# Layer 1's key projection placed in layer 0's routing stage, and the combination of layer 0's experts done on VectorE alone

## The chip, the cores and the metric

The kernel runs on one core of a Trainium2 chip. The metric is device time in microseconds (us), the median of three runs. Five engines work from queues of their own: TensorE (PE in the profile, PEld its weight loads), VectorE (DVE), ScalarE (ACT), GpSimd (POOL) and SyncE (SP, which issues nearly all transfers). They meet only through semaphores: a `wait_ge` on one engine holds everything that is queued behind it on that engine.

## What is computed

Two layers on 2048 tokens of width 256, each a cross attention over 1601 context rows and a mixture of eight experts. The change lies between layer 0's routing and layer 1's attention. Of the reference it touches these lines:

```python
# layer 0, mixture of experts: two experts per token, then combine, normalise, residual
out = jnp.einsum('ted,te->td', y, combine)
out = _ln(out + xf, ln_g, ln_b)                 # xf is the normalised x; x = x + out
...
# layer 1, attention: 16 heads of 16
q = (x1 @ wq.T).reshape(b, n, HEADS, HEAD_DIM).transpose(0, 2, 1, 3)   # x1 = _layernorm(x)
k = (x2 @ wk.T).reshape(b, m, HEADS, HEAD_DIM).transpose(0, 2, 1, 3)   # x2 = the context
v = (x2 @ wv.T).reshape(b, m, HEADS, HEAD_DIM).transpose(0, 2, 1, 3)
```

Layer 1's keys and values depend on the context alone, so nothing of layer 0 is needed for them. Its queries need the whole of layer 0.

## The kernel before

The kernel is a row of stages, each a block that ends when all its engines have come to its end. The four that matter:

- **route0** (function at L1431). For each of 16 token tiles TensorE projects the attention's output (bank OUT), VectorE adds the residual and takes the moments, GpSimd makes the root (`pow`, L1521), VectorE normalises, TensorE turns the tile and projects the router's logits. In groups of four tiles VectorE picks two experts and, after a counting matmul (L1682, L1683, bank POS), works out slots (`slots`, up to L1601). GpSimd then sends each token's row to two slots of `xbuf0` by indirect transfers (`send`, L1517): eight per group, 32 in all. Its queue is in program order, and the block ends after the last send has landed.
- **experts0** (L1686). 40 tiles of 128 rows in a loop. SP loads rows from `xbuf0` (L1738): `load(0)` and `load(1)` first, and `load(i + 4)` when tile i + 2 has been turned. TensorE's order in step i is: turn tile i + 2 (L1845), first matmul of tile i + 1 (L1853), turn the hidden rows of tile i, second matmul of tile i - 1. So the loaded rows of tile 2 stand ahead of everything in step 0.
- **combine0** (L1884). SP loads the expert outputs in four groups (`got`, L1930), `wk1`, `ctxT`, gain, shift, `wv1`, three more groups, `wq1`. VectorE runs a written order: `join(q)` (two scaled sums, L2025 and L2028, then moments), `low` of some projection units, `finish(q - 1)` (L2037 to L2041, then moments), `normalize(q - 2)`. TensorE projects keys in eight units, values in 13 tiles, then turns and projects queries in eight units, over a ring of four banks. ScalarE rounds each unit to float16 (`hi`, L1985), VectorE takes the rest (`lo`, L2052), and SP stores both, three transfers a unit (L1953), to `k1` and `q1` in memory. GpSimd sets all of `vS` to one (L1966), adds the shift to x (L1973, 128x1024 each) and makes roots (L1964).
- **attention1** (L2178). SP loads `q1` and `k1` (L2266, L2267); the first maxima of the scores can start when the first of them have landed.

The order around combine0 that the change replaces:

```python
            for q in range(GROUPS + 3):
                if q < GROUPS:
                    join(q)
                for u in range(max(q - 1, 0) * AT_ONCE, min(q * AT_ONCE, KU)):
                    low(u)
                if 1 <= q <= GROUPS:
                    finish(q - 1)
                if 2 <= q < GROUPS + 2:
                    normalize(q - 2)
```

Of the kernel before, what the change touches and what calls it, by code (L numbers as in the profile page):

```python
# [110 lines left out]
def build(nc, args, out):  # L111
    ctx = ExitStack()
    with ctx:
# [54 lines left out]
        with ExitStack() as layer0:  # L168
# [16 lines left out]
            stage(attention0, c, d, psum, carve(area, packed.spare), packed.bias, whole, n_act, av)  # L185
        with ExitStack() as layers:
            xy = sb(layers, "x_and_y", [P, NT, D + ROW0], F32)
            x1, y = xy[:, :, 0:D], xy[:, :, D:]
            wgt = sb(layers, "wgt0", [P, 2, NT], F32)
            with ExitStack() as scope:  # L190
# [8 lines left out]
                stage(route0, a, c, d, psum, av, x1, y, wts, wgt, tile_expert, tile_row, expert_f)  # L199
                stage(experts0, c, d, psum, wts, tile_expert, tile_row, expert_f)  # L200

            ctxT, rest = big[:, 0:KD * SK], big[:, KD * SK:]
            vS, spare = rest[:, 0:KT * H * 2 * DK1], rest[:, KT * H * 2 * DK1:]
            clear_semaphores()
# [3 lines left out]
            with ExitStack() as scope:  # L208
                q2 = [sb(scope, f"q2_{b}", [P, S], F16) for b in range(BUFS)]
                k2 = [sb(scope, f"k2_{b}", [P, SK], F16) for b in range(BUFS)]  # L210
                stage(combine0, a, c, d, psum, x1, y, wgt, q2, k2, xn, ctxT.rearrange("p (k s) -> p k s", k=KD),
                      vS.rearrange("p (t h e) -> p t h e", t=KT, h=H), spare)
                stage(attention1, a, d, c, psum, q2, k2, vS.rearrange("p (t e) -> p t e", t=KT), av1, xy, r1)
# [1207 lines left out]

def layernorm_tile(V, st, src, stats, mv, var, var_ready):
# [8 lines left out]
def route0(nc, sem, sb, a, c, d, psum, av, x1, y, wts, wgt, tile_expert, tile_row, expert_f):  # L1431
# [25 lines left out]
    past, moved = (av[:, i * n:(i + 1) * n].rearrange("p (t e) -> p t e", e=E) for i in range(2))  # L1457
    fills = av[:, 2 * n:2 * n + E * NT].rearrange("p (e t) -> p e t", e=E)
# [17 lines left out]
    x_loaded = [sem(f"x_loaded4_{q}") for q in range(GROUPS)]  # L1476
    OUT, TURN, POS, COLS = 0, 3, 6, 7
    LOGIT = (5, COLS)
# [9 lines left out]
    with nc.Block() as block:  # L1488
        @block.sync
        def _(sp):  # L1490
# [11 lines left out]
            sp.dma_start(wts.b2[:], a["b2_0"].rearrange("e n -> (e n)").unsqueeze(0).broadcast_to([P, E * D])).then_inc(wts.loaded, DMA)  # L1502
            sp.wait_ge(wts.loaded, 4 * DMA)

        @block.gpsimd
        def _(pool):
# [5 lines left out]
            def send(q):  # L1512

                pool.wait_ge(slot_ready, q + 1)
# [15 lines left out]
        def _(act):  # L1530
# [7 lines left out]
            for t in range(NT + AHEAD + GATES):  # L1538
# [6 lines left out]
                if ended(t, GATES):  # L1545
                    exp((t - GATES) // Q)

        @block.vector
        def _(dve):
# [89 lines left out]
            slot_tiles()  # L1639

        @block.tensor
        def _(pe):
# [3 lines left out]
            pe.wait_ge(wo_loaded, DMA)  # L1646
            for t in range(NT + PLACES + 1):
# [16 lines left out]
                if 0 <= s < NT:  # L1664
# [10 lines left out]
                    mm.then_inc(logit_done, 1)  # L1675
                if ended(t, PLACES):
# [9 lines left out]
def experts0(nc, sem, sb, c, d, psum, wts, tile_expert, tile_row, expert_f):  # L1686
# [46 lines left out]
    with nc.Block() as block:  # L1733
        @block.sync
        def _(sp):
# [5 lines left out]
            load(1, 1)  # L1741

# [14 lines left out]
            for i in range(N - 5, N + 2):  # L1757
                partial(i)

# [124 lines left out]
def combine0(nc, sem, sb, a, c, d, psum, x, y, wgt, q2, k2, xn, ctxT, vS, spare):  # L1884

# [3 lines left out]
    gain, shift = sb("ln_g_b", [P, D], F32), sb("ln_b_b", [P, D], F32)  # L1889
    w = {n: sb(n, [P, KD, D], F32) for n in ("wq1", "wk1", "wv1")}  # L1890
    RING = 4
    n = RING * CHUNK // 2
    hi, lo = (spare[:, i * n:(i + 1) * n].bitcast(F16).rearrange("p (u s) -> p u s", u=RING) for i in range(2))
# [6 lines left out]
    rstd = [sb(f"rstd6_{i}", [P, NT], F32) for i in range(2)]  # L1900
    Q = CHUNK // P
    GROUPS = NC
    SPLIT, VALUE, TURN = 0, 4, 6
    k_blocks = [(b, min(CHUNK, SK - b)) for b in range(0, SK, CHUNK)]
# [950 lines left out]
```

## Time and profile before

| | us |
|---|---|
| median of three runs | 1682.12 (1680.18 to 1685.11) |
| the profiled execution, whole | 1680.37 |
| its span in the trace | 1678.6 |
| route0, from its first transfer to that of experts0 | 486.4 to 599.3 |
| experts0, to its last send | 599.3 to 793.7 |
| combine0, first transfer to that of attention1 | 800.1 to 889.0 |

The page names PE as the busiest engine (87% of the span), then DVE (67%), ACT (54%) and POOL (28%). These are averages over stages with different limits. Over combine0 PE is busy for little more than half of the time and DVE for some 70%, so the stage has to be read from its own waits. Times in the rows below are counted from the start of the span. A stretch of the timeline shows when a group of instructions started, how long it lasted, its engine, line, operation and tiles, and in brackets how long the engine had been idle and what released it.

### The profile page before, as it was taken

To read this page: it belongs to the slowest core of one execution; us is meant where nothing else is said; L and a number is where in the kernel's file an instruction comes from. 1 tells how busy PE (TensorE), PEld (TensorE's weight loads), DVE (VectorE), ACT (ScalarE), POOL (GpSimd) and SP (SyncE) were. 2 spreads that over 40 slices of the span, in tenths; PEclk is the share of its full clock that TensorE was granted. 3 is DMA by queue.
4 is the path that set the end of the run, shared out by engine and by line. 5 is a ranking of instruction groups with operands and counts; after the bars stand their busy time and mean duration, and the time that the engine had idled before them with its cause. 6 is when DMAs were issued, how large, how long until landed. Compare 5 with 4: busy or idle time off the path is not lost. (4 is left out here: it accounts for less than half of the span.)

```text
span 1678.6 us, 30366 instructions
## 1 busy us (share of the span) xinstructions
PE 1464.1 (87%) x9956; PEld 720.4 (43%) x9957; DVE 1133.0 (67%) x2659; ACT 907.7 (54%) x1897; POOL 462.6 (28%) x402
## 2 busy tenths in 40 slices
PE   7986999999979459997464999999999999839998
PEld 3433444444448336665230233333333334527776
DVE  8615777777735546665687999999999993611111
ACT  4543777777720023332120699999999997212221
POOL 7632666665622623333412000000000000221111
PEclk9987999999989779999685799999999999859999
DMA  6354222227336211110522000010000000523441
GB/s 213 107 189 148 87 87 87 87 87 214 79 127 236 73 56 57 55 52 25 194 79 60 14 26 14 14 26 13 15 25 14 25 2 2 187 94 120 136 143 48
DMA packets 104938, 139.18 MB, mean 83 GB/s; under 512 B 16976, under 2 KB 83415, under 8 KB 104415
## 3 DMA queue, kind: packets, MB, share of 16 engines
q1 hardware_dynamic: 98398, 123.58, 23.6%
q0 software_dynamic: 6400, 13.83, 2.4%
q8 instruction: 78, 1.28, 0.3%
q14 instruction: 62, 0.50, 0.1%
HBM read 81.42 MB, written 60.47 MB: 85 GB/s over the span
## 5 line engine op out<-in xcount | busy, mean ns | idle before, releaser
L2300 ACT ACTIVATE prob<-psum 128x512 f32<-128x512 f32 (+1 forms) x832 | 445.8, 595 | 93.6 <-PE psum L2424 81.6
L2338 DVE TENSOR_REDUCE mx<-psum 128x2 f32<-128x802 f32 x512 | 470.3, 987 | 20.4 <-PE psum L2408 19.5
L2438 PE MATMUL psum<-prob,big 128*32 128x256 f32 (+1 forms) x3328 | 266.3, 392 | 4.6 <-ACT accs L2294 4.6
L901 POOL TENSOR_SCALAR attention_room<-attention_room 128x416 f32<-128x416 f32 x128 | 200.2, 1564 | 172.9 <-DVE attention_room L935 172.9
L2408 PE MATMUL psum<-k,q 48*128 48x401 f16 x1024 | 183.9, 355 | 29.6 <-DVE mx L2338 15.4
L944 DVE CUSTOM_DVE_ANT_0 mask_area<-psum,mask_area 128x416 f32<-128x416 f32 x256 | 140.6, 587 | 52.0 <-PE psum L984 52.0
L911 ACT ACTIVATE attention_room<-mask_area,attention_room 128x416 f32<-128x416 f32 x256 | 162.1, 636 | 22.4 <-DVE attention_room L944 22.4
L2424 PE MATMUL psum<-q,k 49*128 49x512 f16 (+1 forms) x832 | 167.2, 387 | 0.0
L2381 POOL TENSOR_TENSOR rstd<-var,mhalf 128x1 f32<-128x1 f32 x8 | 5.1, 638 | 525.7 <-DVE var L1428 525.7
L969 PE MATMUL psum<-mask_area,attention_room 128*64 128x512 f32 (+1 forms) x512 | 137.4, 616 | 1.0 <-DVE big L929 1.0
L920 ACT COPY mask_area<-psum 128x512 f32<-128x512 f32 (+1 forms) x128 | 95.4, 746 | 68.5 <-PE psum L1001 61.9
L2408 PEld LDWEIGHTS psum<-k,q 48*128 48x128 f16 x1024 | 49.7, 93 | 172.3 <-DVE mx L2338 134.1
L1787 ACT ACTIVATE hidT<-psum,cols 128x128 f32<-128x128 f32 x160 | 60.3, 457 | 116.7 <-PE psum L1861 116.7
L2438 PEld LDWEIGHTS psum<-prob,big 128*32 128x32 f32 (+1 forms) x3328 | 65.8, 108 | 119.3 <-issue 72.2
L2756 ACT ACTIVATE hidT<-psum,cols 128x384 f32<-128x384 f32 x64 | 37.2, 581 | 130.5 <-PE psum L2807 130.5
L984 PE MATMUL psum<-attention_room 64*128 64x416 f16 x768 | 91.3, 345 | 11.3 <-DMA attention_room<-kl_d 11.1
L2424 PEld LDWEIGHTS psum<-q,k 49*128 49x128 f16 (+1 forms) x832 | 55.7, 95 | 82.8 <-ACT prob L2300 66.3
L2807 PE MATMUL psum<-rowsT,big 128*128 128x384 f32 x256 | 85.7, 494 | 0.7 <-DVE rowsT L2769 0.7
L2818 PE MATMUL psum<-big,hidT 128*128 128x256 f32 x384 | 84.2, 379 | 0.0
L1869 PE MATMUL psum<-w,hidT 128*128 x320 | 78.5, 389 | 6.2 <-issue 6.1
L984 PEld LDWEIGHTS psum<-attention_room 64*128 64x128 f16 x768 | 27.5, 95 | 121.8 <-DVE attention_room L944 93.5
L1853 PE MATMUL psum<-w,rowsT 128*128 x160 | 78.3, 612 | 0.9 <-issue 0.6
(278 smaller groups left out, 2099.6 us busy)
## 6 DMA issues: line engine op xcount, KB each, us to landing
xbuf_d<-zeros SPq DMA_DIRECT2D x8, 2064.0 KB, 10.4
big<-in_w SPq DMA_DIRECT2D x16, 1024.0 KB, 9.3
w<-in_w SPq DMA_DIRECT2D x2, 4096.0 KB, 23.6
xbuf_d<-zeros SPq DMA_DIRECT2D x1, 6168.0 KB, 32.1
rows<-xbuf_d SPq DMA_DIRECT2D x8, 771.0 KB, 4.9
rows<-xbuf_d SPq DMA_DIRECT2D x40, 129.0 KB, 2.1
k<-k_d SPq DMA_DIRECT2D x32, 150.1 KB, 3.1
qh_d<-high SPq DMA_DIRECT2D x32, 128.0 KB, 1.8
```

The costliest lines, as they stand in the source:

```text
L901: nc.gpsimd.tensor_scalar(prob[u % TLAG][:, 0, :], prob[u % TLAG][:, 0, :], recip[:, u % TLAG, 0:1], None, ALU.mult).then_inc(pool_scaled, 1)
L911: nc.scalar.activation(prob[u % TLAG][:, h, :], masked[u % SLAG][:, h, :], ACT.Exp, scale=-1.0, bias=low[:, u % SLAG, h:h + 1], accum_out= ...
L920: nc.scalar.copy(turned[k % 2][:, some, i * P:(i + 1) * P], turns[:, some, :]).then_inc(act_copied, 1)
L944: V.tensor_tensor_reduce(masked[n % SLAG][:, h, :], psum[:, SCORE + n % 2 * G0 + h, 0:PACKED_KEYS], bias[:, t, 0:PACKED_KEYS], -DK0 ** -0. ...
L969: mm = T.matmul(psum[dims, ACC, :], v[g % 3][keys, blk, dims], turned[k % 2][keys, at, :], start=(blk == 0), stop=(blk == BLK - 1))
L984: mm = T.matmul(psum[:, SCORE + n % 2 * G0 + h, 0:PACKED_KEYS], a[rows, cols], b[rows, :], start=first, stop=last)
L2300: nc.scalar.activation(prob[0:n_keys, i % NP, :], psum[0:n_keys, SCORE + i % SCORE_PLACES, :], ACT.Exp, scale=DK1 ** -0.5).then_inc(exp_do ...
L2338: V.tensor_reduce(out, psum[:, place(n):place(n) + G0, 0:MAX_BLOCK], AX.X, ALU.max).then_inc(max_free, 1)
L2408: mm = T.matmul(psum[:, place(n) + h, 0:MAX_BLOCK], q2[k % BUFS][rows, q0:q0 + P], k2[k % BUFS][rows, k0:k0 + MAX_BLOCK], start=True, stop ...
L2424: T.matmul(psum[0:n_keys, SCORE + i % SCORE_PLACES, :], k2[k % BUFS][rows, t * P:t * P + n_keys], q2[k % BUFS][rows, q0:q0 + CHUNK], start ...
L2438: mm = T.matmul(psum[s * VW:(s + 1) * VW, ACC, cols], vS[0:n_keys, t, h * VW:(h + 1) * VW], prob[0:n_keys, (n * SUB + s) % NP, cols], star ...
L2807: mm = T.matmul(psum[:, HID + f % 2, 0:CAP1], wts.w1[b][:, k, f * P:(f + 1) * P], rowsT[b][:, k, :], start=(k == 0), stop=(k == KD - 1))
```

## The change

Four parts, as the diff has them:

1. **Keys in route0.** SP loads `wk1`, `ctxT`, `wv1`, `wq1`, gain and shift into parts of `big` after the last output projection. TensorE projects the eight key units there, each into a bank of its own: two before the last counting matmul, six after it. ScalarE and VectorE split them into `hi` and `lo` at the end of their queues. GpSimd sets the ones of `vS` (13 x 16 x 16 elements per partition) ahead of its last eight sends. The scratch of `slot_tiles` moves to the other end of `av`.
2. **Stores of the keys in experts0.** SP issues six transfers of 128 x 1601 float16 behind `load(0)` and `load(1)` and ahead of the other loads.
3. **combine0.** Key units, their loads and stores are gone. VectorE adds the shift to x at the start. Per group it runs join, moments, (got - mean) * gain, * rstd + x, moments, without leaving a group, and for q >= 2 the `lo` of group q - 2. ScalarE normalises groups 0 to 2 (bias `lift`, from two small GpSimd operations), VectorE the last one. SP stores `hi` before it waits for `lo`.
4. `clear_semaphores()`, with its barrier, moves from before combine0 to before route0.

```diff
@@ build @@
             stage(attention0, c, d, psum, carve(area, packed.spare), packed.bias, whole, n_act, av)
+        clear_semaphores()
...
-            clear_semaphores()
@@ route0, sync @@
+            sp.wait_ge(out_done, NT)
+            sp.dma_start(kv1.wk, a["wkT"].rearrange("(k p) n -> p k n", p=P)).then_inc(ctx_loaded, DMA)
+            for k in range(KD):
+                sp.dma_start(kv1.ctxT[:, k, :], a["ctxT"][k * P:(k + 1) * P, :]).then_inc(ctx_loaded, DMA)
+            sp.dma_start(kv1.wv, a["wvT"].rearrange("(k p) n -> p k n", p=P)).then_inc(more_loaded, DMA)
...
 (route0, gpsimd, in send(q))
+                if q == GROUPS - 1:
+                    pool.wait_ge(out_done, NT)
+                    nc.gpsimd.memset(kv1.vS[:, :, :, DK1:], 1.0).then_inc(ones_set, 1)
                 pool.wait_ge(slot_ready, q + 1)
@@ route0, scalar and vector, at the end of their queues @@
+            for u, (m, b0, n) in enumerate(K_UNITS):
+                act.wait_ge(k_done, u + 1)
+                nc.scalar.copy(kv1.hi[:, m, b0:b0 + n], psum[:, K_BANKS[u], 0:n]).then_inc(k_hi_ready, 1)
...
+            for u, (m, b0, n) in enumerate(K_UNITS):
+                dve.wait_ge(k_hi_ready, u + 1)
+                V.tensor_tensor(kv1.lo[:, m, b0:b0 + n], psum[:, K_BANKS[u], 0:n], kv1.hi[:, m, b0:b0 + n], ALU.subtract).then_inc(k_lo_ready, 1)
@@ route0, tensor @@
+                if t in K_EARLY:
+                    keys1(K_EARLY[t])
...
+            for u in range(len(K_EARLY), len(K_UNITS)):
+                keys1(u)
@@ experts0, sync @@
             load(0, 0)
             load(1, 1)
+            for m in range(KD):
+                heads = slice(m * H // KD, (m + 1) * H // KD)
+                for i, part in enumerate((kv1.hi, kv1.hi, kv1.lo)):
+                    sp.dma_start(d.k1[heads, i * DK1:(i + 1) * DK1, :], part[:, m, :]).then_inc(kv1.k_stored, DMA)
...
+            sp.wait_ge(kv1.k_stored, KD * 3 * DMA)
@@ combine0, sync @@
-                for i, part in enumerate((hi, lo, hi) if is_q else (hi, hi, lo)):
-                    sp.dma_start(dst[heads, i * DK1:(i + 1) * DK1, b0:b0 + n], part[:, u % RING, 0:n]).then_inc(stored[u % RING], DMA)
+                for ready, part, places in ((hi_ready, hi, (0, 2)), (lo_ready, lo, (1,))):
+                    sp.wait_ge(ready, u + 1)
+                    for i in places:
+                        sp.dma_start(d.q1[heads, i * DK1:(i + 1) * DK1, ch * CHUNK:(ch + 1) * CHUNK], part[:, u % RING, :]).then_inc(stored[u % RING], DMA)
@@ combine0, gpsimd @@
-            nc.gpsimd.memset(vS[:], 1.0).then_inc(v_init, 1)
-                    nc.gpsimd.tensor_tensor(x[:, tiles(q), :], x[:, tiles(q), :], shift[:].unsqueeze(1).broadcast_to([P, Q, D]), ALU.add).then_inc(shift_added, 1)
+            for q in range(GROUPS):
+                root(0, q)
+                root(1, q)
+                if q < GROUPS - 1:
+                    pool.wait_ge(rstd_ready[1], q + 1)
+                    nc.gpsimd.tensor_tensor(lift[:, tiles(q)], mv[1][:, tiles(q), 0], rstd[1][:, tiles(q)], ALU.mult).then_inc(lifted, 1)
+                    pool.wait_ge(lifted, q + 1)
+                    nc.gpsimd.tensor_scalar(lift[:, tiles(q)], lift[:, tiles(q)], -1.0, None, ALU.mult).then_inc(lift_ready, 1)
@@ combine0, scalar @@
+                if ch < NC - 1:
+                    act.wait_ge(lift_ready, ch + 1)
+                    for t in range(ch * Q, (ch + 1) * Q):
+                        nc.scalar.activation(xn[:, t, :], x[:, t, :], ACT.Identity, bias=lift[:, t:t + 1], scale=rstd[1][:, t:t + 1]).then_inc(xn_ready, 1)
@@ combine0, vector; join, finish and normalize are gone @@
+            for q in range(GROUPS):
+                st(V.tensor_tensor(x[:, tiles(q), :], x[:, tiles(q), :], kv1.shift.unsqueeze(1).broadcast_to([P, Q, D]), ALU.add))
+            for q in range(GROUPS):
+                dve.wait_ge(got_loaded[q], DMA)
+                each(q, lambda t: V.scalar_tensor_tensor(got[:, t, 0:D], got[:, t, 0:D], wgt[:, 0, t:t + 1], y[:, t, 0:D], ALU.mult, ALU.add))
+                each(q, lambda t: V.scalar_tensor_tensor(got[:, t, 0:D], got[:, t, D:2 * D], wgt[:, 1, t:t + 1], got[:, t, 0:D], ALU.mult, ALU.add))
                 moments(0, q, got)
+                each(q, lambda t: V.scalar_tensor_tensor(got[:, t, 0:D], got[:, t, 0:D], mv[0][:, t, 0:1], kv1.gain, ALU.subtract, ALU.mult))
                 dve.wait_ge(rstd_ready[0], q + 1)
+                each(q, lambda t: V.scalar_tensor_tensor(x[:, t, :], got[:, t, 0:D], rstd[0][:, t:t + 1], x[:, t, :], ALU.mult, ALU.add))
                 moments(1, q, x)
+                if q >= 2:
+                    lows(q - 2)
+            dve.wait_ge(rstd_ready[1], GROUPS)
+            for t in range((GROUPS - 1) * Q, NT):
+                V.tensor_scalar(xn[:, t, :], x[:, t, :], mv[1][:, t, 0:1], rstd[1][:, t:t + 1], ALU.subtract, ALU.mult).then_inc(xn_last, 1)
+            lows(GROUPS - 2)
+            lows(GROUPS - 1)
```

## Rows read from the trace of the kernel before

**Rows 1.** Busy time by stretch: stretch, us, each engine's busy us (instructions), PEclk, DMA share, GB/s.

```profile
800.00:888.90 88.90, 49.15 (x148) 27.33 (x148) 63.36 (x160) 17.51 (x37) 27.63 (x16) 0.79 0.44 141
888.90:936.00 47.10, 26.06 (x104) 5.54 (x105) 41.31 (x48) 5.19 (x9) 8.71 (x5) 0.50 0.18 41
```

**Rows 2.** Timeline of route0's tail: start, us, engine, line, operation, [idle before, releaser].

```profile
570.23 1.00 PE L1674 MATMUL psum<-gate,yT 128*128 128x8 f32 x4
...
573.73 1.02 POOL L1517 DMA_INDIRECT xbuf_d<-x_and_y,slot  x1 [5.28 <-DVE slot L1601]
...
580.21 0.17 DVE L1601 CAST slot<-slot_f 128x8 int32<-128x8 f32 x1
...
592.96 0.96 POOL L1517 DMA_INDIRECT xbuf_d<-x_and_y,slot  x1 [0.30 <-issue]
...
599.32 15.95 SPq L1738 DMA_DIRECT2D rows<-xbuf_d  x6
```

**Rows 3.** Timeline of the first 20 us of combine0.

```profile
800.08 5.64 POOL L1966 MEMSET big<- 128x6656 f32 x1 [6.40 <-POOLq L123]
...
805.67 1.67 DVE L2025 SCALAR_TENSOR_TENSOR got<-got,wgt,x_and_y 128x256 f32<-128x256 f32 x4 [13.81 <-DMA got<-ybuf_d]
...
810.64 7.51 PE L2076 MATMUL psum<-big,wk 128*128 128x512 f32 x16 [19.36 <-DMA big<-in_ctxT]
...
817.12 2.16 POOL L1973 TENSOR_TENSOR x_and_y<-x_and_y,ln_b_b 128x1024 f32<-128x1024 f32 x1
...
817.38 3.37 DVE L2025 SCALAR_TENSOR_TENSOR got<-got,wgt,x_and_y 128x256 f32<-128x256 f32 x4 [6.27 <-DMA got<-ybuf_d]
```

**Rows 4.** Timeline of combine0: end of one `finish` on VectorE.

```profile
843.95 1.23 DVE L2041 TENSOR_TENSOR x_and_y<-got,x_and_y 128x1024 f32<-128x1024 f32 x1
845.21 1.41 DVE L2014 BATCH_NORM_STATS2 stats<-x_and_y 128x6 f32<-128x256 f32 x4
846.64 0.38 DVE L2017 BATCH_NORM_AGGREGATE mv<-stats 128x2 f32<-128x6 f32 x4
847.06 0.17 DVE L2019 TENSOR_SCALAR var<-mv 128x4 f32<-128x4 f32 x1
```

**Rows 5.** Timeline of combine0: a root on GpSimd beside scaled sums on VectorE.

```profile
832.21 1.67 DVE L2025 SCALAR_TENSOR_TENSOR got<-got,wgt,x_and_y 128x256 f32<-128x256 f32 x4
832.38 1.17 POOL L1964 TENSOR_TENSOR rstd<-var,mhalf 128x4 f32<-128x4 f32 x1 [6.76 <-DVE var L2019]
```

**Rows 6.** Timeline of combine0's end: turn and `lo` of group 2, stores, attention1's first load.

```profile
871.34 1.10 PE L2085 MATMUL psum<-ident,attended_v 128*128 128x128 f32 x8 [0.49 <-DVE attended_v L2047]
...
871.96 13.75 SPq L1953 DMA_DIRECT2D q_d<-big  x18
...
877.57 0.69 DVE L2052 TENSOR_TENSOR big<-psum,big 128x512 f16<-128x512 f32 x1 [1.03 <-ACT big L1985]
...
888.97 0.35 SPq L2266 DMA_DIRECT2D q<-q_d  x1
```

**Rows 7.** Timeline of the first steps of experts0.

```profile
603.46 3.17 PE L1853 MATMUL psum<-w,rowsT 128*128 x4 [0.24 <-issue]
...
603.62 0.33 SPq L1738 DMA_DIRECT2D rows<-xbuf_d  x1
...
606.58 0.21 PEld L1845 LDWEIGHTS psum<-ident,rows 128*128 128x128 f32 x2 [0.91 <-DMA rows<-xbuf_d]
...
607.34 1.98 PE L1853 MATMUL psum<-w,rowsT 128*128 x4 [0.32 <-issue]
```

**Rows 8.** Transfers issued: tiles, queue, count, KB each, median us to landing.

```profile
rows<-xbuf_d SPq DMA_DIRECT2D x40, 129.0 KB, 2.1
...
xbuf_d<-zeros SPq DMA_DIRECT2D x1, 129.0 KB, 14.5
```

**Rows 9.** Busy time by stretch, columns as in rows 1: key stores, then slots being zeroed.

```profile
844.00:846.00 2.00, 2.00 (x11) 1.61 (x10) 1.97 (x4) 1.02 (x3) 0.00 (x0) 1.00 0.51 162
...
397.00:401.00 4.00, 4.00 (x27) 1.62 (x27) 3.14 (x12) 3.42 (x9) 1.86 (x2) 1.00 1.10 330
```

More of the change, by code:

```diff
@@ L1646, in _, with keys1 @@
             pe.wait_ge(wo_loaded, DMA)
+            def keys1(u):
+                m, b0, n = K_UNITS[u]
+                if u == 0:
+                    pe.wait_ge(x1_ready, NT)
+                    pe.wait_ge(ctx_loaded, 3 * DMA)
+                if K_BANKS[u] == TURN:
+                    pe.wait_ge(yT_ready, NT)
+                if K_BANKS[u] == LOGIT[0]:
+                    pe.wait_ge(shifted, GROUPS)
+                if K_BANKS[u] == POS:
+                    pe.wait_ge(slot_ready, GROUPS)
+                for k in range(KD):
+                    mm = T.matmul(psum[:, K_BANKS[u], 0:n], kv1.wk[:, k, m * P:(m + 1) * P], kv1.ctxT[:, k, b0:b0 + n], start=(k == 0), stop=(k == KD - 1))
+                mm.then_inc(k_done, 1)
             for t in range(NT + PLACES + 1):
@@ L1881, with combine0 @@
 Q1_ROWS = 3 * DK1
-def combine0(nc, sem, sb, a, c, d, psum, x, y, wgt, q2, k2, xn, ctxT, vS, spare):
+def combine0(nc, sem, sb, c, d, psum, x, y, wgt, k2, xn, kv1):
     got = sb("got6", [P, NT, 2 * D], F32)
-    gain, shift = sb("ln_g_b", [P, D], F32), sb("ln_b_b", [P, D], F32)
-    w = {n: sb(n, [P, KD, D], F32) for n in ("wq1", "wk1", "wv1")}
     RING = 4
     n = RING * CHUNK // 2
+    spare = kv1.spare
     hi, lo = (spare[:, i * n:(i + 1) * n].bitcast(F16).rearrange("p (u s) -> p u s", u=RING) for i in range(2))
@@ L2019, in moments, with each @@
                 V.tensor_scalar(var[i][:, tiles(q)], mv[i][:, tiles(q), 1], EPS, None, ALU.add).then_inc(var_ready[i], 1)
-            def join(q):
-                dve.wait_ge(got_loaded[q], DMA)
-                for t in range(q * Q, (q + 1) * Q):
-                    st(V.scalar_tensor_tensor(got[:, t, 0:D], got[:, t, 0:D], wgt[:, 0, t:t + 1], y[:, t, 0:D], ALU.mult, ALU.add))
-                st.wait()
-                for t in range(q * Q, (q + 1) * Q):
-                    st(V.scalar_tensor_tensor(got[:, t, 0:D], got[:, t, D:2 * D], wgt[:, 1, t:t + 1], got[:, t, 0:D], ALU.mult, ALU.add))
-                st.wait()
+            def each(q, one):
+                for t in range(q * Q, (q + 1) * Q):
+                    st(one(t))
+                st.wait()
@@ L2069, in _ @@
             T = nc.tensor
-            def project(u, wt, src):
-                is_q, m, b0, n = units[u]
-                if u >= RING:
-                    pe.wait_ge(lo_ready, u - RING + 1)
+            for t in range(KT):
+                r = key_rows(t)
+                if t >= 2:
+                    pe.wait_ge(v_ready, t - 1)
                 for k in range(KD):
-                    mm = T.matmul(psum[:, SPLIT + u % RING, 0:n], wt[:, k, m * P:(m + 1) * P], src[:, k, 0:n], start=(k == 0), stop=(k == KD - 1))
-                mm.then_inc(split_done, 1)
-            def turn(ch):
-                pe.wait_ge(xn_ready, Q * (ch + 1))
+                    mm = T.matmul(psum[0:r, VALUE + t % 2, 0:D], kv1.ctxT[:, k, t * P:t * P + r], kv1.wv[:, k, :], start=(k == 0), stop=(k == KD - 1))
+                mm.then_inc(v_done, 1)
+            for ch in range(NC):
+                if ch < NC - 1:
+                    pe.wait_ge(xn_ready, Q * (ch + 1))
+                else:
+                    pe.wait_ge(xn_last, Q)
                 for k in range(KD):
```

166 lines of the change are left out of this document (56 added, 110 removed).

## The prediction, made blind

> **What bounds the kernel now.** The page ranks engines over the whole span; the change lies in three stages, so I read busy time by stretch first. In combine0 (800.0 to 888.9) nobody is full: DVE 63.36 us of 88.9, PE 49.15 [rows 1]. So waits decide there, and I went on to the timeline of its start, middle and end. VectorE idles 13.81 us for the first expert outputs and 6.27 us more for the second group, which stands on the queue behind `ctxT` and the weights; TensorE waits 19.36 us for `ctxT` [rows 3]. From 805.67 on VectorE is the spine: its order mixes joins, finishes and twelve-odd `lo` operations, and group 3's rows are normalised late. After the last `lo` come the stores (the last 18 issues run from 871.96 to 885.71) and 3.26 us later attention1 loads [rows 6]. In route0 the last limit is GpSimd: from 573.73 to 593.92 sixteen sends, 1.27 us apart, and nothing else is late; experts0 begins 5.4 us after the last [rows 2]. In the first steps of experts0 it is the load of tile 2's rows [rows 7].
>
> **The change part by part.** All in the time of the profiled execution, 1680.37 us.
>
> *combine0.* The first `got` is still SP's first transfer, so VectorE still starts joining at about 805.67. Ahead of that it adds the shift to x: four operations of 1.23 us [rows 4], 4.9 us, in the idle 13.81 us [rows 3]; if that cover were gone they would cost up to 4.9. The other groups of `got` have nothing ahead of them any more, so the 6.27 us wait goes. A group is now: four sets of four scaled sums at 1.67 + 0.03 us [rows 3], two sets of moments at 1.43 + 0.42 + 0.17 us by the starts in [rows 4]. That is 6.80 + 4.04 = 10.84 us; four groups 43.4. The root is wanted one set of sums (1.67 us) after the variance; it took 1.17 us beside sums [rows 5], so it hides, barely. In the order lie four `lo` of 0.69 us [rows 6], 2.8 us, two of them before group 3 ends. Group 3's second variance is ready at 805.67 + 43.4 + 1.4 = 850.5; root and hops 1.5 us, four normalisations at most 1.67 us (as dear as a sum): 853.6. The two `lo` of group 1 hide in the wait for the root. From the start of turning to the end of the second `lo` group 2 took 871.34 to 878.26, 6.9 us [rows 6]: the last `lo` ends at about 860.5. SP has stored `hi` already and issues one or two transfers of some 0.7 us: 861.8. With the 3.26 us to attention1's load: 865.0 against 888.97 [rows 6]. **Gain 24.0 us.** If TensorE runs at its lower clock in the last group (a unit 3.2 instead of 1.9 us, [rows 3, 7]), about 2 us less; if SP's order brings nothing, 1 less. Values are projected from the start, beside the joins: 13 copies on ScalarE, done before the first `lift` at about 820. The `lift` way (root, two small GpSimd operations, four ScalarE passes, turn, projection) may take some 16 us a group; VectorE looks for its result 21 us after the variance, so no wait there. The dropped stores and loads of keys cost nothing here: they lay beside VectorE.
>
> *route0's tail.* GpSimd's queue gets the ones of `vS` in front of its last eight sends, and this queue is the limit. 13 x 16 x 16 = 3328 elements, at the 5.64 us per 6656 of the old memset [rows 3]: 2.8 us; the pieces of 16 are strided, so up to the whole 5.6 us. I take **+2.9**, as the elements are counted. Nothing hides it. The key units hide: loads are issued from about 560 and land before TensorE is free at 571.2; a unit costs 1.9 us (7.51 for four, [rows 3]) to 3.2 us (four matmuls at the lower clock, [rows 7]), eight units 15 to 25.6, plus ScalarE and VectorE on the last 1.4 us: 588 to 598.5. GpSimd now ends at 596.8 and its rows must land. Price 0, at worst +1.7. Two early units delay the last counting matmul by at most 1 us; the slots came at 580.4 [rows 2] and are wanted at 586.7. SP's new wait has only its own loads behind it.
>
> *experts0.* Six stores of 128 x 1601 x 2 bytes, 2.46 MB, stand on SP's queue ahead of `load(2)`. SP's time is small: six issues at 0.7 us end near 604.4, and `load(2)` was issued at 603.62 anyway [rows 7]. The bytes matter. Rows of 129 KB land after 2.1 us, but the one write of 129 KB that stood behind larger writes on the same queue took 14.5 [rows 8], so the queue serves in order. The key stores moved 162 GB/s at a DMA share of 0.51, a full queue of zeros 330 [rows 9]; I take 325, as the stores now come back to back: 7.6 us from about 602 on. `load(2)` lands at 609.8 instead of 606.5, where TensorE waited for it already [rows 7]. That is 3.3 us, and in the idle time TensorE may fall to its lower clock, where the first L1853 took 3.17 instead of 1.98 us [rows 7]: 0.5 taken of 1.2. **+3.8.** Ends: 0 (the transfers share), and 162 GB/s: 15.2 us, so 10.7 + 1.2 = 11.9. A delay here isn't made up, as each tile waits for the one before.
>
> *The clearing of semaphores* moves from one gap to another: 0, give or take 0.5.
>
> **Sum:** -24.0 + 2.9 + 3.8 = -17.3, so 1663.1 on the profiled execution. That lies 1.75 us under the median 1682.12, so the median comes to 1664.8; I say 1665. About 5 us (0.3%) is what a measurement of this kernel can tell from no change: faster means under 1677.
>
> **A rule that speaks against the order.** VectorE was slowed by GpSimd's additions: four sums took 3.37 us instead of 1.67 when one ran beside them [rows 3]. Beside a root the four sums kept their 1.67 us, and the root took 1.17 [rows 5]; so roots get no price in the sum. The Trainium skill, page "SBUF — State Buffer", section "SBUF: two separate sides", says that a VectorE operation with two SBUF inputs and a GpSimd operation that reads SBUF exclude each other for a whole instruction. The additions agree with that; the root row does not show it.
>
> **Rivals.**
> - *Roots block VectorE* (as that rule would have it). Nearly all of VectorE's work in combine0 now has two SBUF inputs. Eight roots at 1.17 us would cost 9.4: gain 14.6, time 1682.1 - 14.6 + 6.7 = 1674. For: the additions. Against: [rows 5]. Chance 0.06.
> - *The stores hold nothing back.* If rows overtake the stores, experts0 costs 0: 1661. For: the short loads never needed much of the DMA. Against: the 14.5 us of [rows 8]. Chance 0.14.
> - *The stores flow at 162 GB/s*: +11.9 instead of 3.8: 1673. For: [rows 9] shows it for exactly these stores. Against: SP's issue was their limit then. Chance 0.10.
> - *Slower: the stores hold experts0 for longer than combine0 gains.* The place is step 0 of experts0. With 24.0 - 2.9 = 21.1 us to lose, the queue would have to drain at 606.5 + 21.1 = 627.6, 25.6 us after 602, that is under 96 GB/s; at 80 GB/s (30.7 us) the time is 1687.3. For: rows of 3202 bytes start at odd places in memory. Against: the old key stores had the same rows and did 162. Chance 0.04.
> - *The chain in combine0 doesn't shorten*, because another engine (ScalarE with `lift`, or the turn at lower clock) becomes the spine: half the gain, 12 us, gives 1677, no change that could be told. For: three engines per group where VectorE did it alone. Against: 5 us of slack per group. Chance 0.06.
>
> **How the numbers follow.** The forecast has 0.60: 1665, its own ends 1662 to 1670 (memset at 5.6, keys late by 1.7, TensorE at its lower clock in the last group). The range takes in rivals one to three: 1658 to 1674, with 2 us of scatter below. Faster 0.90 (forecast and rivals one to three), same 0.06, slower 0.04.
>
> **What would show it.** In combine0 of the changed kernel VectorE should go from about 805 (from the span's first `got`) to the last `lo` in 55 us with no idle time over 2 us, and attention1's first load should come 65 us after combine0's first, where it was 88.9. GpSimd should show a memset of about 2.8 us ahead of its last eight sends, and the step from the first of the sixteen to experts0's first load 2.9 us more. The second L1845 wait on TensorE in experts0 should be about 4 us and end on rows loaded. I am wrong if roots stretch VectorE's sums, if the tail ends on TensorE, or if the rows land behind the stores by more than 5 us.

## The result, and the profile after

The changed kernel takes 1675.61 us (median of 6 runs, 1673.22 to 1678.02) beside 1682.88 for the kernel before on the same chip: ratio 0.9954, 95% interval 0.9939 to 0.9969. The interval stays below 1, so the kernel is faster, but by 7.3 us where 17.3 were forecast, and the time lies 1.6 us above the range. The profiled execution took 1673.22 us, its span 1671.5 (before: 1680.37 and 1678.6).

Stages are counted between SP's first transfers of each, as in the forecast:

| stage, us | before | after | difference | forecast |
|---|---|---|---|---|
| route0, first transfer to experts0's first load | 112.86 | 116.15 | +3.3 | +2.9 |
| experts0, first load to combine0's first | 200.76 | 210.59 | +9.8 | +3.8 |
| combine0, first load to attention1's first | 88.89 | 66.63 | -22.3 | -24.0 |
| start of route0 | 486.46 | 488.67 | +2.2 | 0 |
| all that follows | | | -0.2 | 0 |

combine0 does what was forecast, experts0 does not. The clearing of semaphores hides in two rows: of the 2.2 us at the start of route0 1.2 are its new place (the rest is drift in attention0), and the gap between experts0's last send and combine0's first transfer fell from 6.4 to 4.9. So the loop of experts0 alone, to its last send, grew by 9.8 + 1.5 = 11.3 us.

**combine0.** The stretch of the changed kernel that answers to the first line of [rows 1], with the same columns, then its timeline: start, first group, second group, end.

```profile
815.40:882.00 66.60, 41.14 (x116) 24.36 (x116) 52.64 (x152) 20.09 (x41) 15.67 (x17) 0.78 0.33 111
```

```profile
815.40 4.18 POOL L1997 MEMSET k<- 128x1601 f16 x3 [4.94 <-POOLq L1786]
...
815.41 3.99 SPq L1979 DMA_DIRECT2D got<-ybuf_d  x4
...
815.44 4.63 DVE L2056 TENSOR_TENSOR x_and_y<-x_and_y,big 128x1024 f32<-128x1024 f32 x4 [6.80 <-PEq L1786]
...
822.53 1.67 DVE L2059 SCALAR_TENSOR_TENSOR got<-got,wgt,x_and_y 128x256 f32<-128x256 f32 x4 [2.45 <-DMA got<-ybuf_d]
...
827.87 1.67 DVE L2062 SCALAR_TENSOR_TENSOR got<-got,mv,big 128x256 f32<-128x256 f32 x4
828.05 1.21 POOL L1994 TENSOR_TENSOR rstd<-var,mhalf 128x4 f32<-128x4 f32 x1 [8.47 <-DVE var L2043]
...
833.22 1.67 DVE L2059 SCALAR_TENSOR_TENSOR got<-got,wgt,x_and_y 128x256 f32<-128x256 f32 x4
...
835.53 2.08 ACT L2017 ACTIVATE attended_v<-x_and_y,lift,rstd 128x256 f32<-128x256 f32 x4 [5.36 <-POOL lift L2005]
...
871.44 6.75 SPq L1986 DMA_DIRECT2D q_d<-big  x9
...
873.64 0.69 DVE L2053 TENSOR_TENSOR big<-psum,big 128x512 f16<-128x512 f32 x1 [3.38 <-ACT big L2028]
...
875.36 0.69 DVE L2053 TENSOR_TENSOR big<-psum,big 128x512 f16<-128x512 f32 x1 [1.03 <-ACT big L2028]
882.04 0.35 SPq L2262 DMA_DIRECT2D q<-q_d  x1
```

The shift is added in the wait for the first outputs. One group takes 833.22 - 822.53 = 10.69 us (10.84 forecast), and the scaled sums keep 1.67 us beside a root. VectorE idles once for more than 2 us, 3.38 us for ScalarE's `hi` of the last group; that wait was in the sum, as part of the 6.9 us of a group's turn, though the list of signs left it out. The last `lo` ends at 876.05.

**Tail of route0**, timeline, in place of [rows 2]:

```profile
579.92 7.95 PE L1693 MATMUL psum<-big 128*128 128x512 f32 x24
...
586.49 2.97 DVE L1650 TENSOR_SCALAR row_f<-row_f 128x40 f32<-128x40 f32 x1
586.52 2.90 POOL L1540 MEMSET big<- 128x3328 f32 x1
...
589.59 0.97 POOL L1544 DMA_INDIRECT xbuf_d<-x_and_y,slot  x1 [0.17 <-issue]
...
589.72 3.92 DVE L1672 TENSOR_TENSOR big<-psum,big 128x512 f16<-128x512 f32 x8
...
598.44 0.96 POOL L1544 DMA_INDIRECT xbuf_d<-x_and_y,slot  x1 [0.30 <-issue]
```

TensorE is done with the keys at 587.9, VectorE with their low halves at 593.6, GpSimd with its sends at 599.4. The keys end before the sends; the memset of 2.90 us costs itself.

**First steps of experts0**, timeline, in place of [rows 7]:

```profile
604.82 1.48 SPq L1791 DMA_DIRECT2D rows<-xbuf_d  x2
606.34 8.22 SPq L1798 DMA_DIRECT2D k_d<-big  x6
616.59 0.34 SPq L1791 DMA_DIRECT2D rows<-xbuf_d  x1
```

```profile
610.81 3.78 PE L1911 MATMUL psum<-w,rowsT 128*128 x4 [2.04 <-issue]
623.27 0.69 PE L1903 MATMUL psum<-ident,rows 128*128 128x128 f32 x2 [8.69 <-DMA rows<-xbuf_d]
624.03 3.27 PE L1911 MATMUL psum<-w,rowsT 128*128 x4
```

Here is the loss. `load(2)` is issued 11.8 us after the first load (4.3 before, [rows 7]), behind 8.22 us of stores, and the rows of tile 2 are turned 18.4 us after the first load (7.3 before). TensorE waits 8.69 us for them and goes on at its lower clock (1.2 GHz: the granted clock is 0.50 from 624 to 626), 3.27 us for four matmuls. The view of the line that issues the stores (durations in ns, smallest, median, largest; first and last start), and the busy time of 2 us while they flow (columns of [rows 9]):

```profile
L1798 SPq DMA_DIRECT2D k_d<-big x6: 600/1424/2176, 606.3 to 613.3; - x6
```

```profile
611.00:613.00 2.00, 2.00 (x3) 0.97 (x4) 0.00 (x0) 0.00 (x0) 0.00 (x0) 0.50 0.51 200
```

The first two issues took 0.75 and 0.60 us, where the forecast gave 0.7 to each; the other four took 1.25 to 2.18. The bytes moved at 200 GB/s at a DMA share of 0.51, not at 325; over the whole flow, from 606.34 to 622.0, it was 179 GB/s, loads of rows included.

### The profile page after: what moved, and what is told of

It reads as the page before. It is cut to its first block and busy times, and to the rows that moved or that the text cites. A ratio compares the mean times of both kernels' runs of the same rounds, so it can differ in the third digit from the quotient of the medians.

```text
span 1671.5 us, 30334 instructions
## 1 busy us (share of the span) xinstructions
PE 1470.2 (88%) x9954; PEld 723.3 (43%) x9957; DVE 1133.7 (68%) x2659; ACT 913.9 (55%) x1909; POOL 451.0 (27%) x404
## 5 line engine op out<-in xcount | busy, mean ns | idle before, releaser
L1927 PE MATMUL psum<-w,hidT 128*128 x320 | 78.7, 389 | 5.7 <-issue 5.4
L1911 PE MATMUL psum<-w,rowsT 128*128 x160 | 80.1, 624 | 2.1 <-issue 2.0
```

## Experiments

The theory: the stores lie in a row ahead of one load on which step 0 of experts0 waits (8.2 us of issue and 2.46 MB), and GpSimd's memset lies on the queue that ends route0. The rivals: the bytes cost their time wherever they are put; experts0 was slowed by something else; the combination would have got its gain from the keys' leaving alone. Every kernel below starts from the changed one and was timed against the kernel before on one chip. Chips differ by a few us, so the ratios are compared (the changed kernel: 0.9954). The stages of their profiled executions, counted as above:

| kernel | route0 | experts0 | combine0 | median, ratio and interval |
|---|---|---|---|---|
| before | 112.9 | 200.8 | 88.9 | |
| changed | 116.2 | 210.6 | 66.6 | 1675.61, 0.9954 (0.9939 to 0.9969) |
| stores last in experts0 | 116.3 | 203.4 | 65.7 | 1666.73, 0.9889 (0.9874 to 0.9903) |
| stores on ScalarE's queue | 115.7 | 208.2 | 65.3 | 1670.62, 0.9920 (0.9906 to 0.9935) |
| half of each store, rest last | 116.8 | 207.4 | 66.4 | 1671.69, 0.9922 (0.9905 to 0.9939) |
| stores in route0's tail | 124.0 | 199.7 | 66.7 | 1673.87, 0.9930 (0.9914 to 0.9946) |
| memset one group earlier | 115.6 | 211.3 | 65.4 | 1675.25, 0.9940 (0.9927 to 0.9953) |
| memset in experts0 | 112.5 | 211.1 | 66.1 | 1671.06, 0.9918 (0.9902 to 0.9934) |
| memset in experts0, stores in route0's tail | 121.4 | 199.5 | 65.5 | 1667.78, 0.9894 (0.9875 to 0.9913) |
| stores spread over tiles | 116.0 | 201.5 | 65.7 | 1666.41, 0.9887 (0.9870 to 0.9903) |
| spread, and memset in experts0 | 113.2 | 202.9 | 66.7 | 1664.11, 0.9871 (0.9855 to 0.9888) |
| old order of combine0 | 116.6 | 210.9 | 79.3 | 1688.59, 1.0028 (1.0017 to 1.0038) |

**Stores last.**

```diff
@@ experts0, sync @@
-            for m in range(KD):
-                heads = slice(m * H // KD, (m + 1) * H // KD)
-                for i, part in enumerate((kv1.hi, kv1.hi, kv1.lo)):
-                    sp.dma_start(d.k1[heads, i * DK1:(i + 1) * DK1, :], part[:, m, :]).then_inc(kv1.k_stored, DMA)
...
             for i in range(N - 5, N + 2):
                 partial(i)
+            for m in range(KD):
+                heads = slice(m * H // KD, (m + 1) * H // KD)
+                for i, part in enumerate((kv1.hi, kv1.hi, kv1.lo)):
+                    sp.dma_start(d.k1[heads, i * DK1:(i + 1) * DK1, :], part[:, m, :]).then_inc(kv1.k_stored, DMA)
             sp.wait_ge(kv1.k_stored, KD * 3 * DMA)
```

> The changed kernel with its six key stores moved from the head of SP's part of experts0 to its end, behind the last row load. Theory A (the stores stand ahead of the rows of tile 2 and hold step 0): experts0, from its first load to combine0's first, falls from 210.6 to about 200, the second wait of TensorE on rows (8.7 us) goes, the first matmul L1911 starts under 1 us after the rows are turned where it took 2.5; median 1664 (1675.6 - 11.3). Theory B (the stages before leave TensorE, its register reads or its code in a worse state, the stores only coincide): experts0 stays within 2 us of 210.6 and the median within 2 us of 1675.6. If the stores at the end collide with the last sends, combine0's start shows it: up to 3 us of the gain given back.

The timeline of that kernel: TensorE's first steps, then SP, VectorE and TensorE near the end.

```profile
609.42 3.78 PE L1911 MATMUL psum<-w,rowsT 128*128 x4
612.99 0.54 PE L1903 MATMUL psum<-ident,rows 128*128 128x128 f32 x2
...
777.00 9.39 SPq L1815 DMA_DIRECT2D k_d<-big  x6
...
780.06 0.15 DVE L1883 TENSOR_SCALAR to<-dest 128x1 int32 x1 [1.59 <-issue]
...
783.07 2.92 PE L1927 MATMUL psum<-w,hidT 128*128 x8 [1.29 <-ACT hidT L1845]
```

The second turn has no wait left and comes 7.5 us after the first load. So the stores were the hold. But 7.2 of the 9.8 us came back, not all, and the time is 1666.7, not the 1664 expected: where the stores flow now, the starts of L1927 lie 6.5 and 6.0 us apart (776.55, 783.07, 789.02); at the same place in the changed kernel it is 4.2 to 4.8.

**Stores from ScalarE's queue**, at the same moment.

```diff
@@ experts0, sync @@
-            for m in range(KD):
-                heads = slice(m * H // KD, (m + 1) * H // KD)
-                for i, part in enumerate((kv1.hi, kv1.hi, kv1.lo)):
-                    sp.dma_start(d.k1[heads, i * DK1:(i + 1) * DK1, :], part[:, m, :]).then_inc(kv1.k_stored, DMA)
@@ experts0, scalar, at the start @@
+            for m in range(KD):
+                heads = slice(m * H // KD, (m + 1) * H // KD)
+                for i, part in enumerate((kv1.hi, kv1.hi, kv1.lo)):
+                    act.dma_start(d.k1[heads, i * DK1:(i + 1) * DK1, :], part[:, m, :]).then_inc(kv1.k_stored, DMA)
```

> The same six stores at the same moment, but issued by ScalarE at the head of its part of experts0, so they move the same bytes at the same time on another queue. Theory A1 (what holds the rows is SP's own time for issuing, 8.2 us for six, and its place in one queue): the rows of tile 2 land about 7 us after the first load, as before the change; ScalarE is busy issuing for 8 us and is late for its first activations by some 3 us; median 1667 to 1669. Theory A2 (what holds the rows is the bytes, whichever queue they stand on): rows of tile 2 land 14 us or more after the first load, and the median stays at 1673 or more.

TensorE's timeline:

```profile
612.61 0.66 PE L1904 MATMUL psum<-ident,rows 128*128 128x128 f32 x2 [23.78 <-DMA rows<-xbuf_d]
614.64 0.69 PE L1904 MATMUL psum<-ident,rows 128*128 128x128 f32 x2 [1.38 <-DMA rows<-xbuf_d]
...
621.76 0.44 PE L1904 MATMUL psum<-ident,rows 128*128 128x128 f32 x2 [1.67 <-DMA rows<-xbuf_d]
```

SP's queue is free, and the rows are late all the same: even tile 0 is turned only 6.9 us after its load was issued (605.76), tile 2 after 16.0. `load(2)` can go out only after that turn, so it is late twice. So the stores' bytes hold the rows, whoever issues them; a free issue queue is worth 2.4 us of experts0. The time, 1670.6, lies between the two forecasts. The Trainium skill, page "DMA: Bandwidth & Descriptors", section "Issuing engines are not separate DMA queues", says that transfers started by different engines run on the same 16 DMA engines and interleave; these rows agree.

**Half of each store.**

```diff
@@ experts0, sync @@
-                    sp.dma_start(d.k1[heads, i * DK1:(i + 1) * DK1, :], part[:, m, :]).then_inc(kv1.k_stored, DMA)
+                    sp.dma_start(d.k1[heads, i * DK1:(i + 1) * DK1, 0:800], part[:, m, 0:800]).then_inc(kv1.k_stored, DMA)
...
             for i in range(N - 5, N + 2):
                 partial(i)
-            sp.wait_ge(kv1.k_stored, KD * 3 * DMA)
+            for m in range(KD):
+                heads = slice(m * H // KD, (m + 1) * H // KD)
+                for i, part in enumerate((kv1.hi, kv1.hi, kv1.lo)):
+                    sp.dma_start(d.k1[heads, i * DK1:(i + 1) * DK1, 800:SK], part[:, m, 800:SK]).then_inc(kv1.k_stored, DMA)
+            sp.wait_ge(kv1.k_stored, KD * 6 * DMA)
```

> The changed kernel with the six stores at the start of experts0 cut to columns 0 to 799 of 1536 or more (about half the bytes), and the other columns stored by six more at the end of experts0. Tells what sets the hold of the third row load. If each store's issue takes time by its bytes: the six issue in about 4.2 us instead of 8.2, the third load is issued some 7.5 us after the first instead of 11.8 and lands some 5 us earlier than the 18.4 us after the first load that it took. If issue takes a fixed time for each store (by its 128 rows): 8.2 us again and only the transfer is shorter, the load lands 2 to 3 us earlier. The end of experts0 gives back 2 to 4 us as in the run with all six stores there, so the time is 1671 to 1676 in the first case and 1675 to 1679 in the second.

The timeline's rows of SP's stores, of the third load and of the turn that waits for it:

```profile
605.89 5.41 SPq L1798 DMA_DIRECT2D k_d<-big  x6
...
613.35 15.69 SPq L1791 DMA_DIRECT2D rows<-xbuf_d  x5
...
615.95 0.60 PE L1907 MATMUL psum<-ident,rows 128*128 128x128 f32 x2 [3.32 <-DMA rows<-xbuf_d]
```

The issue shrinks to 5.41 us, between the two forecasts of 4.2 and 8.2, but tile 2 is turned 6.9 us sooner (11.6 after the first load instead of 18.4). Of these 6.9, 2.8 are the earlier issue of `load(2)` (9.0 us after the first load instead of 11.8); the other 4.1 are its shorter way behind fewer bytes. Half of the 6.9 comes back at the end, where the other columns are stored, and of the 9.8 us 3.2 are saved.

**Stores in route0's tail.**

```diff
@@ route0, sync @@
             sp.wait_ge(wts.loaded, 4 * DMA)
+            sp.wait_ge(k_hi_ready, len(K_UNITS))
+            for m in range(KD):
+                heads = slice(m * H // KD, (m + 1) * H // KD)
+                for i in range(2):
+                    sp.dma_start(d.k1[heads, i * DK1:(i + 1) * DK1, :], kv1.hi[:, m, :]).then_inc(kv1.k_stored, DMA)
+            sp.wait_ge(k_lo_ready, len(K_UNITS))
+            for m in range(KD):
+                heads = slice(m * H // KD, (m + 1) * H // KD)
+                sp.dma_start(d.k1[heads, 2 * DK1:3 * DK1, :], kv1.lo[:, m, :]).then_inc(kv1.k_stored, DMA)
             sp.wait_ge(more_loaded, 4 * DMA)
@@ experts0, sync @@
-            for m in range(KD):
-                heads = slice(m * H // KD, (m + 1) * H // KD)
-                for i, part in enumerate((kv1.hi, kv1.hi, kv1.lo)):
-                    sp.dma_start(d.k1[heads, i * DK1:(i + 1) * DK1, :], part[:, m, :]).then_inc(kv1.k_stored, DMA)
```

> The six stores of layer 1's keys leave experts0's SP queue and are issued in the tail of layer 0's routing, the four of the high halves as soon as ScalarE has copied the last bank and the two of the low halves as soon as VectorE has subtracted the last. In the changed kernel those halves are ready near 588 and 593.6 us, the last of GpSimd's sends is issued at 598.4, experts0's first load at 604.8. Theory A (the stores' 8.2 us of issue and their bytes ahead of the third row load are what experts0 lost): experts0's first load to combine0's first transfer falls back from 210.6 us to 198 to 202 (200.8 before the change), without the late tiles that stores at the end of experts0 cost; layer 0's routing stays at 116 us; time 1664 to 1668, ratio to before near 0.989. Rival B (the stores' bytes slow GpSimd's sends instead, which lie on the path): routing grows by 4 to 9 us and the time stays at 1672 to 1676. Rival C (what made experts0 long is not the stores): experts0 keeps its 210 us, time 1675.

Its timeline, and a stretch of busy time:

```profile
593.27 5.75 SPq L1535 DMA_DIRECT2D k_d<-big  x2
...
597.71 0.96 POOL L1553 DMA_INDIRECT xbuf_d<-x_and_y,slot  x1 [0.30 <-issue]
...
611.47 5.77 SPq L1800 DMA_DIRECT2D rows<-xbuf_d  x4
```

```profile
595.00:599.00 4.00, 0.00 (x0) 0.00 (x0) 0.00 (x0) 0.00 (x0) 2.88 (x3) 0.50 0.75 203
```

Rival B held. GpSimd's last send is over at 598.7, as in the changed kernel, but experts0 begins 12.8 us later instead of 5.4. In the code the block waits for the sends to land and not for the stores. So the sends land late, among the stores, at a DMA share of 0.75; the landing itself is not in the trace. experts0 is whole again (199.7), route0 pays 7.8.

**The memset one group earlier.**

```diff
@@ route0, gpsimd, in send(q) @@
-                if q == GROUPS - 1:
+                if q == GROUPS - 2:
                     pool.wait_ge(out_done, NT)
                     nc.gpsimd.memset(kv1.vS[:, :, :, DK1:], 1.0).then_inc(ones_set, 1)
```

> The changed kernel with the ones of vS set ahead of the sends of group 2, in the 5.3 us in which GpSimd waits for that group's slots, and not ahead of the last eight. Theory A (GpSimd's queue alone sets the end of route0): the memset of 2.9 us hides, experts0's first load comes 3 us earlier (113 instead of 116.2 us after route0's first transfer), median 1672.5. Theory B (the key units on TensorE, ScalarE and VectorE end the block, or the last transfers do): no change, 1675.6.

```profile
572.88 2.87 POOL L1540 MEMSET big<- 128x3328 f32 x1
572.96 2.94 DVE L1665 TENSOR_SCALAR x_and_y<-x_and_y,mv,rstd 128x256 f32<-128x256 f32 x1 [5.89 <-POOL rstd L1548]
...
580.73 1.03 POOL L1544 DMA_INDIRECT xbuf_d<-x_and_y,slot  x1 [4.98 <-DVE slot L1631]
```

The memset now fills idle time of GpSimd, and still only 0.6 us came back instead of 3; the time is that of the no-change forecast, for another reason. Beside it VectorE normalises the last tile in 2.94 us; in the changed kernel the same operation takes 0.42. The slots come so much later, and the sends with them. The delay moved from one engine to the other.

**The memset in experts0**, where GpSimd waits for the first variance.

```diff
@@ route0, gpsimd, in send(q) @@
-                if q == GROUPS - 1:
-                    pool.wait_ge(out_done, NT)
-                    nc.gpsimd.memset(kv1.vS[:, :, :, DK1:], 1.0).then_inc(ones_set, 1)
@@ experts0, gpsimd @@
         def _(pool):
+            nc.gpsimd.memset(kv1.vS[:, :, :, DK1:], 1.0).then_inc(ones_set, 1)
...
```

> The changed kernel with GpSimd's memset of the ones moved from ahead of the last eight sends to the start of experts0, where GpSimd waits some 17 us for the first variance anyway. Theory A (the memset lies on the path of the sends and costs its 2.9 us there, and a memset beside VectorE's work only delays what runs at the same time): routing 116.2 to 113.3 us, experts0 unchanged or up to 1 us longer, time 1672 to 1673.5, ratio near 0.9935 to 0.994. Rival (the sends are not what ends the routing, so that the memset there was free, as the run with the memset one group earlier could also be read): 1675.6, ratio 0.9954.

```profile
592.58 0.96 POOL L1540 DMA_INDIRECT xbuf_d<-x_and_y,slot  x1 [0.30 <-issue]
598.37 2.87 POOL L1816 MEMSET big<- 128x3328 f32 x1 [4.83 <-POOLq L1503]
599.10 0.36 SPq L1787 DMA_DIRECT2D rows<-xbuf_d  x1
```

route0 loses 3.7 us and is as short as before the change; experts0 grows by 0.5. The whole memset had been on the path: 2.9 of the 3.7 are its length, the rest is no more than what kernels with the same tail differ by (115.7 to 116.8).

**Both of these moves**, stores in the tail and memset in experts0.

> Both edits: the six stores in the tail of layer 0's routing and the memset at the start of experts0. If the two losses are separate and each is removed, the time is the changed kernel's less both: 1675.6 less 9 to 11 less 2.5 to 3, 1661.5 to 1664, ratio 0.987 to 0.989. If the stores in the tail slow the sends, or the sends' end is no longer what ends the routing once the memset is gone (SP's last wait, the stores' issue until about 600 us), it is no better than the kernel with the stores moved alone.

route0 takes 121.4: 2.6 us less than with the stores in the tail alone, and still 5.2 more than in the changed kernel. The time, 1667.8, misses the 1661.5 to 1664 of two losses removed; the stores' price in the tail is what stays.

**Stores spread over the first tiles**, one behind each of six loads.

```diff
@@ experts0, sync @@
-            for m in range(KD):
...
+            stores = [(m, i, part) for i, part in enumerate((kv1.hi, kv1.hi, kv1.lo)) for m in range(KD)]
...
-            for i in (-2, -1, 0):
+            for i in range(-2, 5):
                 partial(i)
+                if i > -2:
+                    m, part_at, part = stores[i + 1]
+                    sp.dma_start(d.k1[slice(m * H // KD, (m + 1) * H // KD), part_at * DK1:(part_at + 1) * DK1, :], part[:, m, :]).then_inc(kv1.k_stored, DMA)
-            with sp.Fori(0, (N - 6) // 2) as j:
+            with sp.Fori(2, (N - 6) // 2) as j:
```

> The changed kernel with its six stores spread over experts0's first tiles: one store behind each of the row loads 3 to 8, in place of six in a row ahead of load 3 (no store lies ahead of the first three loads). Theory A (experts0 lost its 11 us because six issues and their 2.5 MB lay in a row ahead of one row load; the bytes themselves fit beside the tiles, whose DMA share is some 0.2): the second wait for rows goes back to about 4 us, experts0's first load to combine0's first transfer falls from 210.6 to 200 to 204 us; time 1666 to 1669 beside the changed kernel's 1675.6, ratio to before 0.989 to 0.991, and better than both runs that moved the stores to one place. Rival (2.5 MB at 200 GB/s cost their 12 us wherever they flow, as the runs with the stores in the routing's tail and at the end of experts0 could be read): the tiles 3 to 8 are stretched by 1.3 to 2 us each, experts0 keeps 208 to 212, time 1673 to 1677.

The timeline of its first steps, then the busy time of the stretch in which the stores flow:

```profile
606.71 5.75 SPq L1791 DMA_DIRECT2D rows<-xbuf_d  x4
...
612.50 0.76 SPq L1810 DMA_DIRECT2D k_d<-big  x1
...
614.20 0.63 PE L1903 MATMUL psum<-ident,rows 128*128 128x128 f32 x2
...
619.64 0.65 SPq L1810 DMA_DIRECT2D k_d<-big  x1
```

```profile
606.70:643.00 36.30, 29.27 (x102) 16.59 (x103) 20.54 (x56) 9.36 (x23) 7.47 (x10) 0.89 0.43 112
```

This tells the theory from the rival that bytes cost their time anywhere. The same six transfers in the same stage cost some 2 us: to its last send the loop takes 196.6 us, 194.4 before the change. (The 201.5 beside 200.8 in the table flatter it, as they hold the 1.5 us that the clearing left.) The DMA share rises to 0.43 for 36 us, and TensorE waits 0.52 us for the rows of tile 2 (0.91 before, [rows 7]) and for no later ones of this stretch. Tile 2 is turned 7.5 us after the first load. Each store takes 0.65 to 0.76 us of SP when it stands alone, as the forecast had it; the same stores take 1.37 on average in a row.

**Spread, and the memset in experts0.**

> The same with the memset of the ones moved to the start of experts0 on GpSimd as well. If both losses are independent: the run with the stores spread less the 3.7 us that the memset alone gave back, 1662 to 1665, ratio 0.986 to 0.989. If the memset at the start of experts0 meets VectorE's one-input operations on the first tiles, now that no wait for rows hides it: up to 3 us of it come back, 1665 to 1668.

1664.11 us, ratio 0.9871 (0.9855 to 0.9888): the best kernel of this study, some 14 us under the changed kernel by the ratios and 22 under the one before. Its gain over the spread stores alone is 2.8 us in route0, of which 1.4 in experts0 and 1.0 in combine0 are lost in the one profile; the two intervals overlap, so what the memset adds here is not settled.

**The old order of combine0**, without its key units: the keys, their loads and stores and the ones of `vS` keep their new places, and the shift is added on GpSimd, `join`, `finish` and `normalize` run on VectorE, and `hi` and `lo` are stored together, as before.

```diff
@@ combine0, gpsimd @@
+            for q in range(GROUPS + 1):
+                if q < GROUPS:
+                    nc.gpsimd.tensor_tensor(x[:, tiles(q), :], x[:, tiles(q), :], shift.unsqueeze(1).broadcast_to([P, Q, D]), ALU.add).then_inc(shift_added, 1)
+                    root(0, q)
+                if q >= 1:
+                    root(1, q - 1)
@@ combine0, vector @@
+            def join(q):
...
+            def finish(q):
...
+    units, KU = [], 0
```

> The changed kernel with combine0's old order on all engines (join, finish of the group before, normalise of the one before that; shift added by GpSimd; ScalarE only copies), the keys staying in route0. It parts the gain of combine0 into the keys' leaving and the new order. Theory A (both matter; the old order keeps its collisions with GpSimd's additions, 5 us, and its longer finish): combine0 takes 74 to 78 us from first transfer to attention1's first load, between the 88.9 of before and the 66.6 of the changed kernel; median 1683 to 1687. Theory B (the order alone is the gain, the keys lay beside VectorE): about 85 us and 1694. Theory C (the keys' leaving alone is the gain): 67 to 69 us and 1676 to 1678.

```profile
827.49 2.33 POOL L2011 TENSOR_TENSOR x_and_y<-x_and_y,big 128x1024 f32<-128x1024 f32 x1
827.82 3.47 DVE L2063 SCALAR_TENSOR_TENSOR got<-got,wgt 128x256 f32<-128x256 f32 x4
```

combine0 takes 79.3 us: 9.6 of its gain come from the keys' leaving, 12.7 from the new order. Both matter, as one of the forecasts had it, though the stage lies above its 74 to 78 and the time above its 1687. The additions on GpSimd still double a set of sums (3.47 instead of 1.67). Without the new order the change would have been slower than before (1.0028): 9.6 does not pay for what it costs in route0 and experts0.

## Why the prediction was right or wrong

**The failed step is the hold in experts0.** "SP's time is small: six issues at 0.7 us" and "I take 325, as the stores now come back to back": +3.8 was written, 11.3 measured. Both terms were too small. The six issues took 8.22 us and a pause of 2.0 us followed, so `load(2)` went out at 616.59 and not at the 604.4 on which the sum rested (604.4 counts from experts0 at 599.3; 5.1 us after its start would be 609.9 here, so it is 6.7 late). And the stores moved at 200 GB/s at best. The mechanism was right (stores first, rows behind them, TensorE at its lower clock after the wait), its size was that of the third rival, "the stores flow at 162 GB/s", +11.9. Against that rival I had written that SP's issue was their limit in [rows 9]. The reason was wrong: with stores of 400 KB in place of 128 KB and the six issues in one row, the share stayed at 0.51. What holds it there was not tried. [rows 9] did not show "exactly these stores", but the same tensor's in shorter pieces (at most 512 of the 1601 columns); still they share direction, engine and partitions with the new ones, and the zeros are other transfers. The nearer row should have been the middle of the sum and not its end. That moved 7.5 of the 10.2 us between the forecast and the profiled difference.

**combine0: right in mechanism, 1.7 us too much.** From the first join to the last `lo` 53.5 us (822.53 to 876.05; 54.8 forecast). The first join comes 7.1 us after the first transfer, not 5.6; with the four loads of `got` going out in a row it came after 5.8 to 7.1 in these runs. From the last `lo` to attention1's first load 6.0 us, not 4.5. Together +1.5 - 1.3 + 1.5 = 1.7.

**Tail of route0: right.** The memset took 2.90 us (2.8 forecast), the stage grew by 3.3, and the keys hid. That its price was the memset is shown by the run with the memset in experts0: 3.7 came back. The strided pieces cost nothing extra. (The keys' latest end adds up to 598.2, not 598.5; nothing hung on it.)

**The clearing: right**, +1.2 and -1.5.

**Roots block VectorE: wrong**, as forecast; sums beside roots keep 1.67 us. **The stores hold nothing: wrong**, also from another queue. **The chain doesn't shorten: wrong**, ScalarE has its four passes done 4.3 us after the variance (833.31 to 837.61).

The remaining 0.9 us or so of the difference lie in drift ahead of route0 and in what follows combine0, and were not looked into.

## What to carry to other kernels

Work that is moved under cover takes its transfers along, and they need a place of their own: 2.46 MB in one row cost 8 to 11 us at three places (ahead of a load that is waited for, from either queue, or among sends that end a stage), 4 at the end of the loop, and some 2 us spread one per tile where the DMA share was 0.2 (0.19 over the first 36.7 us of experts0 before the change). These prices of experts0 count its loop to the last send. For the cost of a transfer take the row of the same shape and direction, even when there seems to be a reason why it should do better; bounds are for the other rows. An operation that is moved into one engine's idle time is free only if no neighbour is held by it (2.94 us instead of 0.42 here): look at what the other engine does in that very window.

## What was not expected of the hardware

A memset, which reads nothing, held a VectorE operation for as long as it lasted, in both places where one met it: 2.97 us for a `tensor_scalar` of 128x40 (it starts 0.03 us ahead of the memset and is held all the same; the one of the same shape just before it, L1645, took 0.19), 2.94 us for one of 128x256 (0.42 elsewhere). Beside the memset of 4.18 us at the start of combine0 the four additions with two inputs went on at 1.16 us each (4.63 in all), no slower than the 1.23 of [rows 4]. So not every VectorE operation is held. The form of the operation is what differs, though that third memset was of another type too (float16), and no run parts the two. The section of "SBUF — State Buffer" of the Trainium skill that the prediction used names a second case beside two inputs: an operation in a mode that uses both ports locks against any GpSimd operation, one with two inputs only against a GpSimd operation that reads SBUF. The three memsets agree with that, if the two held operations ran in that mode, which the trace does not name. Only the second half had been weighed against this change.

Issue time was not a property of the transfer alone: a store of the same 400 KB took 0.75 and 0.60 us as the first two of six, 2.18, 1.62, 1.60 and 1.25 as the next four, and 0.65 to 0.76 alone. What inside makes the later ones wait was not tried. Also open is a pause of 2.0 us that the profile puts down to "issue" while stores flow: between the last store and `load(2)` (614.56 to 616.59), and ahead of TensorE's first L1911 (610.81), where the rows had been copied at 609.2. In the run with the stores last, TensorE has no such pause there, and VectorE has one of 1.59 us beside the stores (780.06).
